# High and fp16 low products in turn instead of in runs, in the scaled pairs of a conditional FFN

## The diff under test

In a scaled pair `high` and `low16`, which ran eight or sixteen products of a kind, are replaced by `both_words`, which multiplies a block's high words and then its fp16 low words, block by block. The start and stop flags and the semaphore move with it.

```diff
-            def high(two, h, first):
-                for k in range(KT):
-                    last = nc.tensor.matmul(g_ps[two][h][:, :], xt_hi[two][:, k, :], w[:, k, cols(h)],
-                                            start=(first and k == 0), stop=(not first and k == KT - 1))
-                if not first:
-                    last.then_inc(s_g, 1)
-
-            def low16(two, h, first, ks=range(KT)):
+            def both_words(two, h, ks=range(KT)):
+
                 for k in ks:
+                    nc.tensor.matmul(g_ps[two][h][:, :], xt_hi[two][:, k, :], w[:, k, cols(h)],
+                                     start=(k == 0), stop=False)
                     last = nc.tensor.matmul(g_ps[two][h][:, :], lo16[two][:, k, :], w16[:, k, cols(h)],
-                                            start=(first and k == 0), stop=(not first and k == KT - 1))
-                if not first and KT - 1 in ks:
+                                            start=False, stop=(k == KT - 1))
+                if KT - 1 in ks:
                     last.then_inc(s_g, 1)
...
-                    high(two, 0, True)
+                    both_words(two, 0, range(KT // 2))
                     if end_third_of(pair) is not None:
                         end_third(end_third_of(pair), (s + 1) % TWO, pair - 1)
-                    low16(two, 0, False)
+                    both_words(two, 0, range(KT // 2, KT))
...
-                    low16(two, 1, True)
-                    high(two, 1, False)
+                    both_words(two, 1)
```

## The program it belongs to

```python
W = weights[condition]                    # 16 tables of 64 x 64, one chosen for each batch
y = einsum('bct,bcd->bdt', x, W)          # x: 128 x 64 x 1024, fp32
w = w_q.astype(float16) * scale[None, :]  # 1024 x 1024, from int8
out = x + einsum('bsi,io->bso', y, w) + bias
```

## Where the time went without the edit

| what | before |
|---|---|
| time, median of 3 runs | 536.23 us (536.23 to 536.52) |
| the profiled execution: its time, its span | 536.57 us, 534.9 us |
| TensorE matmuls busy | 528.5 us (99%), 2350 matmuls |
| TensorE weight loads busy | 350.1 us (65%) |
| VectorE, ScalarE, GpSimd busy | 84%, 85%, 78% |
| granted TensorE clock | 0.998 of full speed |
| share of TensorE in the chain that ended last | 97% |

### Its profile

The page is one execution under the profiler, slowest core; times in us unless marked ns, Lnnn a source line. Parts: engine busy times, 40 slices in busy tenths (PEclk is TensorE's granted clock), DMA queues, the critical chain, the costliest instruction groups (busy, mean ns, idle before and its releaser), DMA issues.

```text
span 534.9 us, 9059 instructions
## 1 busy us (share of the span) xinstructions
PE 528.5 (99%) x2350; PEld 350.1 (65%) x2350; DVE 447.8 (84%) x552; ACT 454.5 (85%) x707; POOL 419.1 (78%) x266
## 2 busy tenths in 40 slices
PE   8999999999999999999999999999999999999997
PEld 4788776666666666666666666666666666666664
DVE  7888788988888888888888888888898888988874
ACT  6788889888988988988988988999989999898661
POOL 2546878887787887787887878899988999878783
PEclk9999999999999999999999999999999999999999
DMA  6988687778877778777779777788789797886656
GB/s 184 240 191 217 166 206 204 182 184 218 195 184 209 170 192 227 172 195 191 180 203 217 175 201 182 187 216 181 190 195 219 201 201 179 225 200 146 191 119 237
DMA packets 58764, 103.94 MB, mean 194 GB/s; under 512 B 6609, under 2 KB 41682, under 8 KB 58738
## 3 DMA queue, kind: packets, MB, share of 16 engines
q1 hardware_dynamic: 49058, 71.13, 42.5%
q0 software_dynamic: 8640, 31.46, 35.6%
q10 hardware_dynamic: 1040, 1.05, 0.6%
HBM read 69.01 MB, written 34.60 MB: 194 GB/s over the span
## 4 chain that ended last, share of the span: by engine, by line
PE 97%; DMA 1%; DVE 1%; ACT 0%; SPq 0%; issue 0%; DVEq 0%; POOL 0%; POOLq 0%
PE g_ps L824 39%; PE g_ps L831 36%; PE o_ps L902 11%; PE g_ps L811 11%; DMA wq_words<-in_L_ffn_w_q_dram 1%; PE g_ps L922 0%; PE g_ps L853 0%; DVE gg L682 0%; DVE w L698 0%; ACT w L520 0%; POOL xt_lo L421 0%; DVEq L142 0%; ACT gg L515 0%; SPq L284 0%; SPq L291 0%
## 5 line engine op out<-in xcount | busy, mean ns | idle before, releaser
L824 PE MATMUL g_ps<-w,xt_hi 128*128 128x512 f32 x896 | 237.0, 407 | 0.0
L682 DVE TENSOR_TENSOR gg<-g_ps,gg 64x512 fp32r<-64x512 f32 x248 | 170.9, 689 | 41.7 <-ACT gg L515 35.4
L831 PE MATMUL g_ps<-w,lo 128*128 128x512 f16 x896 | 203.8, 380 | 0.0
L824 PEld LDWEIGHTS g_ps<-w,xt_hi 128*128 128x128 f32 x896 | 168.6, 188 | 42.6
L515 ACT ACTIVATE gg<-g_ps 64x512 fp32r<-64x512 f32 x248 | 146.2, 590 | 51.6 <-PE g_ps L824 42.5
L380 POOL TENSOR_TENSOR res<-res,bias_bc 128x1024 f32<-128x1024 f32 x60 | 129.6, 2161 | 58.9 <-DVE res L710 58.6
L710 DVE TENSOR_TENSOR res<-o_ps,low 64x1024 f32<-64x1024 f32 x120 | 146.7, 1222 | 8.2 <-ACT low L532 4.6
L831 PEld LDWEIGHTS g_ps<-w,lo 128*128 128x128 f16 x896 | 81.2, 98 | 104.9 <-issue 15.5
L371 POOL TENSOR_TENSOR lo<-xt,xt_hi 128x1024 f16<-128x1024 f32 x56 | 140.9, 2516 | 3.7 <-ACT xt_hi L482 3.5
L532 ACT ACTIVATE low<-o_ps 64x1024 f32<-64x1024 f32 x124 | 125.4, 1011 | 7.0 <-PE o_ps L902 5.4
L676 DVE STREAM_TRANSPOSE xt<-xq 128x1024 f32<-128x1024 f32 x62 | 77.2, 1245 | 23.2 <-POOL xq L387 20.9
(11 more groups left out here) (55 smaller groups left out, 180.1 us busy)
## 6 DMA issues: line engine op xcount, KB each, us to landing
out_dram<-res SPq DMA_DIRECT2D x61, 512.0 KB, 3.1
xq<-in_x_dram SPq DMA_DIRECT2D x240, 128.0 KB, 4.1
res<-in_x_dram POOLq DMA_DIRECT2D x60, 512.0 KB, 5.6
wq_words<-in_x_dram SPq DMA_DIRECT2D x2, 512.0 KB, 6.5
xq<-out_dram SPq DMA_DIRECT2D x8, 128.0 KB, 3.8
res<-in_x_dram SPq DMA_DIRECT2D x2, 512.0 KB, 4.6
xq<-in_x_dram SPq DMA_DIRECT2D x12, 64.0 KB, 2.4
out_dram<-wq_words SPq DMA_DIRECT2D x3, 256.0 KB, 3.8
```

Of the source, the lines that this page charges most:

```text
L682: nc.vector.tensor_tensor(gg[two][b][rows(1 - b), cols(h)], g_ps[two][h][rows(b), :], gg[two][b][rows(b), cols(h)].bitcast(fp32), ALU.subtract
L824: last = nc.tensor.matmul(g_ps[two][h][:, :], xt_hi[two][:, k, :], w[:, k, cols(h)], start=(first and k == 0), stop=(not first and k == KT ...
L831: last = nc.tensor.matmul(g_ps[two][h][:, :], lo16[two][:, k, :], w16[:, k, cols(h)], start=(first and k == 0), stop=(not first and k == K ...
```

## Expected

The prediction took TensorE to bound the kernel, busy 99% of the span. Steps at changes of kind added 0.47 to 0.50 us a pair, 26 to 28 us over 56 pairs, giving 563 us, 8 times in 10 between 543 and 592 us.

## On the chip

Run time went up by 2.7%.

The kernel went from 536.23 us (median of 4 runs, 536.22 to 536.52) to 550.66 us (median of 4, 550.60 to 550.72): 14.4 us more, a ratio of 1.0268 with a 95% interval of 1.0256 to 1.0281. The forecast was 563 us, with a range of 543 to 592 us. So the direction and the range held, and the size was nearly double of what came.

The account below looks back on a forecast made before the run.

Parts of the forecast that it names:

- TensorE bounds the kernel: Whole kernel: TensorE is busy 99% of the span, the chain runs through it for 97%, so added time is paid in full.
- The costly direction: At changes from high to fp16 in scaled pairs: the fp16 weight load comes late, idle 0.28 us in each pair.
- The sum: Scaled pair's matmul steps: 8.14 us before, 8.61 us after; 0.47 to 0.50 us more, 26 to 28 us over 56 pairs.
- a step of 0.26 us from high to fp16: From the last of three high matmuls, put at 304.46, to the first fp16 one at 304.72; counted 16 times after.
- The case towards 590 us: At each change, the late fp16 load of 98 ns stands in the open, if the fp16 run had hidden part of it.
- The strongest way to the other side: High steps fall from 0.232 to 0.217 us with fp16 loads between, 896 times, ending at 523 us; chance of faster 0.11.

## Afterwards

### Why the prediction was right in direction and nearly double in size

The main cause of the 14.4 us: an fp16 weight load of full width (128 columns) is not done beneath a high (4-byte) matmul, but only starts when that matmul has streamed out. With the products in runs of eight and sixteen this happened once in a scaled pair, after the change 16 times. A couple of one high and one fp16 product then took 0.463 us instead of 0.449 us. Shown: with 127 instead of 128 columns in 12 of a pair's 16 fp16 products, their loads went beneath the high matmul and the kernel took 539.6 us instead of 550.7 us, while the same narrowing in the kernel with runs changed nothing (536.2 us).

- TensorE bounds the kernel, so what the order adds is paid in full. Right: TensorE was busy 99% before and after, and the pairs lengthened on average by 8.38 - 8.12 = 0.26 us, which 56 times is 14.6 us.
- The costly direction is from high to fp16, because the fp16 load comes late. Right: with loads of 127 columns in 12 of a pair's 16 fp16 products, which don't come late, 11.1 of the 14.4 us went away.
- The sum took a step of 0.26 us from high to fp16 and 0.22 us back, 0.48 us for a couple. The 0.26 us are the step that failed: a couple took 0.463 us. They came from taking the mean duration of a high matmul (407 ns) off the end of a group of three. That mean mixes two kinds of record, of about 395 ns and of up to 585 ns, as the line's own minimum, median and maximum show, and a narrow window gives the start of the last one directly. Both views are of the kernel before, first the summary of the line and then a timeline of PE:

```profile
L824 PE MATMUL g_ps<-w,xt_hi x896: 387/395/585, 75.5 to 530.9; 128*128 128x512 f32 x180
```

```profile
304.48 0.40 PE L824 MATMUL g_ps<-w,xt_hi 128*128 128x512 f32 x1
```

  The fp16 matmul behind it starts at 304.72, so the step was 0.24 us. With it the predicted pair is 16 x 0.24 + 16 x 0.22 + 4 x 0.232 = 8.29 us and the pair before 8.12 us, a difference of 0.17 us or 9 us in all. An error of 0.02 us in one step, times 15 x 56 places, was worth 17 us. So the mean duration made the forecast too long by 17 us, and what the sum didn't hold made it too short by 5 us. Some 1.3 us of these are the 2-column matmul, below; the rest is less than 0.005 us for each of 840 places, and the rows have steps of 0.01 us.
- The forecast left out the 2-column matmul, which stands in 26 of the 56 pairs. With a high product behind it, its 4-byte load has nothing to hide under. With the low words first in the second half of the columns, which puts an fp16 product there and takes one of 16 changes away, the kernel took 548.3 us, 2.4 us less. In the trace the 26 pairs with this matmul became 0.07 us shorter and those without it 0.02 us, so some 1.3 us are this term's.
- The case towards 590 us, the fp16 load of 98 ns in the open at each change, had no sum behind it (0.098 us at 15 x 56 places would be 82 us). It did not come: the next load follows the late one within 0.01 to 0.02 us, so its matmul starts almost at once.
- The strongest way to the other side, that a 4-byte load between fp16 loads makes the high step as short as the fp16 step (523 us), fell: with the late load out of the way (127 columns) a couple took 0.447 us, as in runs (0.449 us), and not 0.434 us.

What stays open: the cost is not the same for each change. Runs of four, two and one of a kind took 542.7, 544.2 and 550.7 us, with 3, 7 and 15 changes more per pair than before: 6.4, 8.0 and 14.4 us. Part of this is the 2-column matmul. Pairs without it took 8.19, 8.18 and 8.34 us where the kernel before had 8.11 us, which is 0.027, 0.010 and 0.015 us a change; pairs with it took 8.29, 8.34 and 8.42 us where that had 8.13 us, 0.08, 0.14 and 0.06 us more than the changes alone give. Why these sizes differ, no run took apart. The sum doesn't close to the last microsecond either: 0.0165 us a change, as the 127 columns give it, at 15 x 56 places makes 13.9 us, and with the 2-column matmul 15 us or more, where 14.4 us were measured.

### What to carry to other kernels

On a TensorE-bound kernel with matmuls of two operand widths, group the products of a kind, and look at each change for a weight load that the matmul before it can't cover: a full fp16 load behind a 4-byte matmul, or a 4-byte load behind a tiny matmul. Judge by the distance from one pattern to its next repetition over many repetitions, not by idle time of the weight loads (208 us more here for 14 us) and not by a start worked out from a mean duration, since an error of 0.02 us in a step done 840 times is larger than the whole effect.

### What the runs showed that was not expected

- One stationary column less turns the load of an fp16 operand from 0.10 us that wait for the end of a high matmul into 0.14 us that don't, and wins 11 us in this order of products (nothing in runs of eight and sixteen).
- With 64 of 128 stationary columns in the fp16 products between full high products, the loads of both kinds stood in the open: 0.77 us for a couple instead of 0.46 us, and 753.9 us for the kernel. The narrow load itself took 0.11 us, no less than the full one.
